# Four-layer graph network, attention stage: the order of the work on TensorE, VectorE and ScalarE is laid out anew

### What does this kernel compute?

```python
q = (x @ Wq + bq).reshape(n, H, C)              # n = 4096, H = 4, C = 32
k = (x @ Wk + bk).reshape(n, H, C)
v = (x @ Wv + bv).reshape(n, H, C)
attn = jnp.einsum('nhc,mhc->hnm', q, k) / np.float32(np.sqrt(C))
mask = adj == 0.0
neg = jnp.where(mask[None], -jnp.inf, attn)
m = jnp.max(neg, axis=-1, keepdims=True)
e = jnp.where(mask[None], 0.0, jnp.exp(neg - m))
denom = jnp.sum(e, axis=-1, keepdims=True)
out = jnp.einsum('hnm,mhc->hnc', e / denom, v)
beta = jax.nn.sigmoid(jnp.concatenate([out, x_r, out - x_r], axis=-1) @ Wb)   # x_r = x @ Ws + bs
return beta * x_r + (1.0 - beta) * out
```

### Which lines change?

The order of the work in the last stage is written anew on three engines at once; no instruction is added or left out. The four score pieces of a step stand in two pairs. The products of a head stand in three runs (two, four and two quads) where they stood in six. The transposes of a tile are spread over later places, and no longer in the order of the quads. In even tiles the quads 2, 5 and 7 go out of PSUM through VectorE and in odd tiles 3 and 6; before, 2 and 5 of every tile and 7 of even ones did. VectorE's scaling of a head moves from the even step to the start of the odd one. `turn_no` numbers the transposes in TensorE's new order.

```diff
--- before.py
+++ after.py
@@ -340,36 +340,32 @@
 
         STEPS = HEADS * HT
         QUADS = NT // 4
-        take = {}
-        n_act = n_dve = 0
-        for s in range(STEPS):
-            for q in range(QUADS):
-                if q in (2, 5) or (q == 7 and s % 2 == 0):
-                    take[s, q] = ("dve", n_dve)
+        TURNS = (((2, 2), (2, 4), (2, 5), (2, 6), (2, 7), (1, 0), (1, 2), (1, 3), (1, 4), (1, 1)),
+                 ((2, 5), (2, 6), (1, 0), (2, 7), (1, 1), (1, 3)))
+        DVE_QUADS = ((2, 5, 7), (3, 6))
+        turn_no, n_act, n_dve = {}, 0, 0
+        for step in range(STEPS * HC + 3):
+            for lag, q in TURNS[step % 2]:
+                if not 0 <= step - lag < STEPS * HC:
+                    continue
+                if q in DVE_QUADS[(step - lag) % 2]:
+                    turn_no[step - lag, q] = ("dve", n_dve)
                     n_dve += 1
                 else:
-                    take[s, q] = ("act", n_act)
+                    turn_no[step - lag, q] = ("act", n_act)
                     n_act += 1
-        assert n_act % 2 == 0
 
         def tile(jj, s):
 
             return not isinstance(jj, int) or 0 <= STEPS * jj + s < STEPS * HC
-
-        def order(jj, s, q):
-
-            if s < 0:
-                jj, s = jj - 1, s + STEPS
-            who, k = take[s, q]
-            return who, (n_act if who == "act" else n_dve) * jj + k
 
         def counts(jj, tiles, quads):
 
             at = {}
             for s in tiles:
                 for q in quads:
-                    who, n = order(jj, s, q)
-                    at[who] = n + 1
+                    who, n = turn_no[STEPS * jj + s, q]
+                    at[who] = max(n + 1, at.get(who, 0))
             return at
 
         def quad(l, j, q):
@@ -780,9 +776,9 @@
                 for q in quads:
                     if q % 4 == 0:
                         pe.wait_ge(exp3, 2 * sg + q // 4 + 1)
-                    who, n = order(jj, s, q)
+                    who, n = turn_no[sg, q]
                     if who == "act":
-                        slot = take[s % STEPS, q][1] % 2
+                        slot = n % 2
                         wait(pe, ev_a, n - 1)
                     else:
                         slot = 2
@@ -836,32 +832,32 @@
                     if tile(jj, HT * (h - lag)):
                         values(jj, h - lag, quads)
 
-                scores(0)
-                turns(2, (3,))
-                if i == 1:
+                natural = i == 0 and tile(jj, HT * (h - 2))
+                if i == 0:
+                    turns(2, (2,))
+                    scores(0)
+                    scores(1)
+                    products(2, (6, 7))
+                    turns(2, (4, 5, 6))
+                    scores(2)
+                    scores(3)
+                    turns(2, (7,))
+                    turns(1, (0, 2))
+                    if natural:
+                        head_natural(jj, h - 2)
+                    turns(1, (3, 4, 1))
+                else:
+                    scores(0)
+                    scores(1)
                     products(1, (0, 1))
-                turns(2, (4,))
-                if i == 0:
-                    products(2, (6,))
-                turns(2, (5,))
-                scores(1)
-                if i == 0:
-                    products(2, (7,))
-                if i == 1:
-                    products(1, (2,))
-                turns(2, (6,))
-                scores(2)
-                if i == 1:
-                    products(1, (3,))
-                turns(2, (7,))
-                turns(1, (0,))
-                scores(3)
-                turns(1, (2,))
-                if i == 0 and tile(jj, HT * (h - 2)):
-                    head_natural(jj, h - 2)
-                turns(1, (1,))
-                if i == 1:
-                    products(1, (4, 5))
+                    turns(2, (5, 6))
+                    turns(1, (0,))
+                    scores(2)
+                    scores(3)
+                    turns(2, (7,))
+                    turns(1, (1,))
+                    products(1, (2, 3, 4, 5))
+                    turns(1, (3,))
 
             pe.wait_ge(pp_act, PPA * NC)
             pe.wait_ge(pp_dve, PPD * NC)
@@ -1021,30 +1017,45 @@
 
             def out_of_psum(jj, s, quads):
                 for q in quads:
-                    who, n = order(jj, s, q)
+                    who, n = turn_no[STEPS * jj + s, q]
                     if who == "act":
                         act.wait_ge(turn_a, n + 1)
                         i = s % HT
                         act.copy(probt[:, 4 * q:4 * q + 4, i * P:(i + 1) * P],
-                                 turned[take[s % STEPS, q][1] % 2][:, :].rearrange("p (m n) -> p m n", m=4))\
+                                 turned[n % 2][:, :].rearrange("p (m n) -> p m n", m=4))\
                             .then_inc(ev_a, 1)
 
             def step3(jj, s):
                 h, i = divmod(s, HT)
-                if tile(jj, s - 1):
-                    exps(jj, s - 1, 0)
-                if i == 0 and tile(jj, HT * (h - 2)):
-                    gg = HEADS * jj + h - 2
-                    act.wait_ge(pv_mm, gg + 1)
-                    wait(act, head_nat, gg)
-                    act.copy(headt[:, :], sums[:, 0:HW]).then_inc(headt_out, 1)
-                if tile(jj, s - 2):
-                    out_of_psum(jj, s - 2, range(4, QUADS))
-                if tile(jj, s - 1):
-                    exps(jj, s - 1, 1)
-                    if isinstance(jj, int) and (jj, s) == (0, 1):
+
+                def exp(half_):
+                    if tile(jj, s - 1):
+                        exps(jj, s - 1, half_)
+
+                def out(lag, quads):
+                    if tile(jj, s - lag):
+                        out_of_psum(jj, s - lag, quads)
+
+                if i == 0:
+                    exp(0)
+                    out(2, (1, 3))
+                    exp(1)
+                    out(2, (4,))
+                    if tile(jj, HT * (h - 2)):
+                        gg = HEADS * jj + h - 2
+                        act.wait_ge(pv_mm, gg + 1)
+                        wait(act, head_nat, gg)
+                        act.copy(headt[:, :], sums[:, 0:HW]).then_inc(headt_out, 1)
+                    out(2, (6,))
+                else:
+                    out(2, (0, 2, 4, 1))
+                    exp(0)
+                    out(2, (5,))
+                    if (jj, s) == (0, 1):
                         projections_over(act)
-                    out_of_psum(jj, s - 1, range(4))
+                    out(1, (0,))
+                    exp(1)
+                    out(2, (7,))
                 if s == 4 and tile(jj, -1):
                     act.wait_ge(dots_done, 4 * jj)
                     act.activation(dots[:, 2, :], dots[:, 1, :], ACT.Exp, scale=-1.0).then_inc(gate_act, 1)
@@ -1464,54 +1475,68 @@
                                          ALU.add, ALU.max, qmax3[:, s % 2, k:k + 1]).then_inc(sc3_out, 1)
 
             def out_of_psum(jj, s, q):
-                if (s % STEPS, q) in take and take[s % STEPS, q][0] == "dve":
-                    _, n = order(jj, s, q)
+                who, n = turn_no[STEPS * jj + s, q]
+                if who == "dve":
                     i = s % HT
                     dve.wait_ge(turn_d, n + 1)
                     dve.tensor_copy(probt[:, 4 * q:4 * q + 4, i * P:(i + 1) * P],
                                     turned[2][:, :].rearrange("p (m n) -> p m n", m=4)).then_inc(ev_d, 1)
 
+            def largest(jj, s):
+                dve.wait_ge(sc3_out, NQ * (STEPS * jj + s + 1))
+                dve.tensor_reduce(negmax3[:, s % 2:s % 2 + 1], qmax3[:, s % 2, :], AX.X, ALU.max, negate=True)\
+                    .then_inc(max3, 1)
+
             def step3(jj, b, s):
                 h, i = divmod(s, HT)
                 live = tile(jj, s)
 
                 def out(lag, q):
-                    if isinstance(jj, int) and (jj, s, lag) == (0, 1, 1):
+                    if (jj, s, lag, q) == (0, 2, 2, 2):
                         projections_over(dve)
                     if tile(jj, s - lag):
                         out_of_psum(jj, s - lag, q)
 
-                group = i == 0 and tile(jj, HT * (h - 2))
+                group = tile(jj, HT * (h - 2))
                 gg, hd = HEADS * jj + h - 2, (h - 2) % HEADS
-                if live:
-                    masked(jj, b, s, 0)
-                out(2, 5)
-                if group:
-                    dve.wait_ge(exp3, 2 * HT * (gg + 1))
-                    dve.scalar_tensor_tensor(dsum[:, hd, :], den3[:, hd, 0, :], 1e-30, den3[:, hd, 1, :],
-                                             ALU.max, ALU.add).then_inc(dinv_chain, 1)
-                if live:
-                    masked(jj, b, s, 1)
-                if group:
-                    dve.wait_ge(dinv_chain, 2 * gg + 1)
```

(56 more changed lines are left out.)

### What does the profiler show before the change?

The page is one execution under the profiler, slowest core; times in us unless marked ns, Lnnn a source line. Parts: engine busy times, 40 slices in busy tenths (PEclk is TensorE's granted clock), DMA queues, the critical chain, the costliest instruction groups (busy, mean ns, idle before and its releaser), DMA issues.

```text
span 2121.6 us, 36635 instructions
## 1 busy us (share of the span) xinstructions
PE 2062.3 (97%) x14080; PEld 1463.5 (69%) x14080; DVE 1756.0 (83%) x3583; ACT 1343.5 (63%) x1651; POOL 699.6 (33%) x384
## 2 busy tenths in 40 slices
PE   8999899979999999999899999999999999999997
PEld 3444588858888888887566666666666666666664
DVE  5998889967888888886788888888888888888885
ACT  0000277844444554552588888888888888888886
POOL 1333233220000000003544454544545446454421
PEclk9999999999999999999999999999999999999999
DMA  9888899957776777765522232222322223222200
GB/s 364 314 301 294 290 337 350 366 199 258 279 263 248 274 265 253 264 203 174 191 78 63 88 95 61 85 59 92 95 61 84 59 93 95 61 80 63 94 11 6
DMA packets 104621, 366.64 MB, mean 173 GB/s; under 512 B 9088, under 2 KB 31104, under 8 KB 100352
## 3 DMA queue, kind: packets, MB, share of 16 engines
q1 hardware_dynamic: 103680, 362.20, 49.4%
q0 software_dynamic: 768, 2.10, 0.3%
HBM read 353.78 MB, written 10.49 MB: 172 GB/s over the span
## 4 chain that ended last, share of the span: by engine, by line
PE 81%; DVE 10%; POOL 3%; ACT 2%; issue 2%; DMA 1%; SPq 1%; DVEq 0%; ACTq 0%; POOLq 0%
PE turned L792 21%; PE sums L809 11%; PE pair L773 11%; PE pair L608 10%; PE turned L671 5%; PE turned L680 5%; PE sums L680 5%; DVE low L1236 3%; PE pair L575 3%; PE pair L573 3%; PE pair L574 3%; DVE score L1463 2%; PE sums L818 1%; POOL rstd L1071 1%; POOL var_e L1069 1%
## 5 line engine op out<-in xcount | busy, mean ns | idle before, releaser
L792 PEld LDWEIGHTS turned<-ident,score 128*128 128x128 f32 x4096 | 458.6, 142 | 195.7 <-issue 105.7
L792 PE MATMUL turned<-ident,score 128*128 128x128 f32 x4096 | 588.6, 279 | 1.7 <-ACT probt L1028 1.6
L1019 ACT ACTIVATE score<-score,negmax 128x2048 f32<-128x2048 f32 x256 | 515.0, 2012 | 27.4 <-DVE negmax L1513 27.4
L1028 ACT COPY probt<-turned 128x512 f32<-128x512 f32 x704 | 396.0, 588 | 125.7 <-PE turned L792 122.7
L773 PE MATMUL pair<-keys,qs 128*128 128x512 f32 x1024 | 369.2, 442 | 5.5 <-DVE qmax L1463 3.1
L1471 DVE COPY probt<-turned 128x512 f32<-128x512 f32 x320 | 220.4, 689 | 133.1 <-PE turned L792 132.9
L1069 POOL TENSOR_SCALAR var_e<-mv 128x2 f32<-128x2 f32 (+1 forms) x48 | 40.1, 835 | 879.2 <-DVE mv L1405 460.9
L1463 DVE CUSTOM_DVE_ANT_0 score<-pair,mask 128x1024 f32<-128x1024 f32 x256 | 311.4, 1218 | 10.9 <-PE pair L773 7.8
L1463 DVE CUSTOM_DVE_ANT_0 score<-pair,xb 128x1024 f32<-128x1024 f32 x256 | 311.8, 1218 | 10.2 <-PE pair L773 8.7
L809 PE MATMUL sums<-probt,xa 128*32 128x256 f32 x4096 | 300.2, 388 | 0.0
L1126 POOL TENSOR_SCALAR mask<-rows 128x1024 bf16<-128x1024 f32 x64 | 233.2, 3644 | 99.6 <-DMA rows<-in_adj_rows 95.8
(11 more groups left out here) (139 smaller groups left out, 2737.2 us busy)
## 6 DMA issues: line engine op xcount, KB each, us to landing
raw<-in_adj_cols SPq DMA_DIRECT2D x128, 1024.0 KB, 5.2
rows<-in_adj_rows SPq DMA_DIRECT2D x32, 2048.0 KB, 7.5
cols<-in_adj_cols SPq DMA_DIRECT2D x128, 512.0 KB, 4.7
rows<-in_adj_rows SPq DMA_DIRECT2D x128, 512.0 KB, 4.6
qs<-q_dram SPq DMA_DIRECT2D x128, 64.0 KB
q_dram<-q_out SPq DMA_DIRECT2D x8, 512.0 KB, 4.8
rest_in<-rest_dram SPq DMA_DIRECT2D x16, 256.0 KB, 2.7
xa<-in_x SPq DMA_DIRECT2D x4, 512.0 KB, 10.8
```

The lines of the kernel that those rows point to most:

```text
L792: mm = pe.transpose(turned[slot][:, m * P:(m + 1) * P], score[s % 2][:, t * P:(t + 1) * P], ident[:, :])
L1019: act.activation(score[s % 2][:, m], score[s % 2][:, m], ACT.Exp, bias=negmax3[:, s % 2:s % 2 + 1], accum_out=den3[:, h, half_, i:i + 1]). ...
L1028: act.copy(probt[:, 4 * q:4 * q + 4, i * P:(i + 1) * P], turned[take[s % STEPS, q][1] % 2][:, :].rearrange("p (m n) -> p m n", m=4))\
```

### What were the times without the change?

| | |
|---|---|
| time, median of 3 | 2125.92 us (2123.41 to 2131.83) |
| profiled execution | 2123.39 us, span 2121.6 us |
| granted TensorE clock | 0.991 over the span |
| busy over the span | PE 97%, PE weight loads 69%, DVE 83%, ACT 63%, POOL 33% |
| the last stage | about the last 1070 us of the span, 64 heads |
| one exponential, ACT | 2012 ns x256 |
| one masked piece, DVE | 1218 ns x512 |
| one copy out of PSUM | ACT 588 ns x704, DVE 689 ns x320 |

### What was predicted before the run?

The prediction took TensorE to bound the last stage: 2126 us, less 66 for fewer switches between kinds of work, plus 29 for waits given back, made 2089 us. Its range was 2060 to 2124 us, eight times in ten.

### What happened to the run time?

The kernel now needs 3.2% less time.

| | before | after |
|---|---|---|
| median of the runs | 2125.28 us (2123.41 to 2131.83, 4 runs) | 2057.22 us (2055.19 to 2060.95, 4 runs) |
| profiled execution, span | 2121.6 us | 2059.2 us |
| from the first head turned back to the last | 1037.81 us | 975.13 us |
| usual head (three of four) | 16.51 us | 15.46 us |
| head with the gate's dot products (every fourth) | 16.9 us | 16.0 to 16.2 us, two at 15.46 |

The ratio is 0.9676, 95% interval 0.9651 to 0.9701: 68 us less. The length of a head is the time between the starts of the matmuls that turn one head and the next back (`head_natural`). They lie 62.7 us closer together over the stage, and that is the difference of the two spans (62.4 us); nothing ahead of the last stage moved.

What follows compares the result with a forecast made beforehand.

Steps and rivals of the forecast that it cites:

- TensorE's own queue sets the pace: Last stage: TensorE bounds it, busy 299.5 of 300 us, the chain of waits never leaving it; a head takes 16.6 us.
- The saving by fewer switches: TensorE, last stage: three product runs fewer save 0.87 us a head, paired scores 0.16; 1.03 a head, 66 us over 64 heads.
- The 0.16 us for putting scores in pairs: TensorE's score pieces: pairing saves four switches of some 0.04 us a head (0.47 against an estimated 0.43), 0.16 us.
- The waits given back: TensorE waiting for masked pieces, ScalarE's PSUM buffers and VectorE delayed by dot products: estimated 0.45 us a head, 29 us in all.
- a layout of the queues by hand: Transposes of quads 0 and 2 reach ScalarE's buffers some 0.3 us early; the gate's dot products delay VectorE once in four heads.
- The way to slower: Three queues lock together; TensorE waits over 1.3 us a head for buffers and masked pieces, near 2145 us; slower: 0.10.

### Why the time fell by more than was predicted

The prediction was 2089 us, 2060 to 2124; measured were 2057.22, below the whole range. The direction and the source of the saving were right. The term that took 29 us off it again was wrong, and one part of the saving was put in the wrong place.

The main cause of the measured gain is that the products of a head stand in three runs where they stood in six. With six runs put back into the new kernel and all else kept, the program took 2108.28 us, 51 us more, of a gain of 68.

- **That TensorE's own queue sets the pace** was right. A usual head took 16.51 us before and takes 15.46 after, both without leaving TensorE in the chain of waits.
- **The saving by fewer switches**, forecast as 1.03 us a head and 66 us in all, was right in sum: a usual head is 1.05 us shorter. Of it, 0.87 us was forecast for the three product runs that went, and with these runs put back a usual head took 16.32 us, 0.86 more.
- **The 0.16 us for putting scores in pairs** was wrong. It rested on an estimate of 0.43 us for a score piece without a switch, which no run shows: two pieces take 0.93 to 0.95 us together and 0.94 apart, so pairs save about 0.03 us a head. By the chain of waits the rest came from two other places. Before, a score piece stood behind one of the product runs and took 0.67 us for 0.47, 0.20 where the forecast had 0.15; and the transposes that stand behind no products took 0.10 us less in all, 0.09 of it at one quad whose weight loads had stood idle for 0.32 us until VectorE's copy was done. That these 0.18 us (0.03, 0.05 and 0.10) came where 0.16 was forecast is luck.
- **The waits given back, forecast as 0.45 us a head and 29 us in all**, are the step that failed. Usual heads have none in the chain of waits. The head with the gate's dot products is some 0.6 us longer than its neighbours, but such a head had been 0.4 us longer before as well. The mean head lies 0.15 us above the usual one now (15.61 and 15.46) and lay 0.10 above before (16.61 and 16.51), so 0.05 us a head was given back, 3 us in all. With it the sum is 66 - 3 = 63 us, which is what the two profiled executions differ by (62.4 us); with 29 us it was 37. The medians differ by 68 us; of the four runs of each kernel the profiled one was the fastest before and the slowest after.
- **Where that step went wrong**: a layout of the queues by hand had the transposes of quads 0 and 2 reach ScalarE's two PSUM buffers 0.3 us too early in every head. With 0.50 us more work a head on ScalarE a usual head grew by only 0.17 us, all of it at the transposes of these quads, so they had 0.33 us to spare. In the trace of the new kernel ScalarE runs a little ahead of TensorE (its first exponential of an even step starts at 1532.51 us, and the transposes that close TensorE's step before it only at 1532.80); that the layout had this offset wrong is likely and not shown. VectorE had more to spare: two additions that hold it for 0.75 us a head left three heads of four within 0.03 us, and the fourth grew by 0.3. These two are single runs.
- **The way to slower, that the queues lock into each other**, did not happen here, but it was near. One quad of transposes moved ahead of a score piece and two quads of products, with the scores apart besides, took the program to 2116.46 us; with that quad back in its place and three score pairs still apart it was 2072.65 us. So 0.78 us a head hung on where one quad of four transposes stood against ScalarE's exponential of 2 us: turned 1.5 us sooner, it waited for a PSUM buffer that ScalarE empties only behind that exponential.
- **What the new queues of the other engines are worth.** The three product runs alone, put into the kernel before with its old queues for VectorE and ScalarE, took 2135.87 us, ratio to before 1.0044 (1.0027 to 1.0061): the same switches saved and the whole saving lost. In its trace VectorE's queue has a copy in front whose transposes now come behind the long run, and it stands idle for 2.65 us with a finished score piece waiting; in two heads of four VectorE and ScalarE then hold TensorE up. The gain comes out of TensorE's switches, but it needs a new order of the transposes, the scores and the other two queues to be collected. That experiment does not tell which of these parts is the one that is needed.

Not tried: the remaining 0.19 us of a usual head's 1.05, which is read from the chain of waits alone; and the dot products moved or taken out. That they are what makes every fourth head longer is read from the chain of waits, in which they stand, and not from a run.

The Trainium skill, "TensorEngine Tiling (Array Packing)", section "PSUM Bottleneck", says that copying out of PSUM may become the limit once tiling has made TensorE four times faster, and to use both ScalarE and VectorE for it. Both are used here, at 90% and 91% busy after the change, and they were not the limit; with one quad turned too early the PSUM buffers became it.

### What carries over to other kernels?

Where the chain of waits never leaves TensorE, count the runs of each kind of work and price each change of kind by itself. Here a product run cost 0.14 us of its own and 0.15 to 0.20 us in the group behind it, while changes between scores and transposes cost next to nothing. Both prices are read off the chain by comparing a group of one size with its double, and one that stands behind another kind with one that does not. Before merging runs, look what each other engine has at the head of its queue while the long run lasts: it must be work whose input is there already. Do not book waits of a few tenths of a microsecond from a layout drawn by hand; a little idle work added to one engine measures how much room there is.

### What did the runs show of the hardware that was not expected?

A single run of eight product records costs 0.57 us on TensorE for 0.43 us of work, four transposes behind it 0.59 for 0.44, two score matmuls behind it 0.67 for 0.47; but scores and transposes change places almost for free (0.47 and 0.44 us alone, 0.94 and 0.87 doubled). VectorE and ScalarE at 91% and 90% busy left the chain of waits on TensorE in three heads of four, and two additions that hold VectorE for 0.75 us a head, which took it from 272.7 to 280.5 us of 300, lengthened only one head of four.
